# Two late head groups' first weight-fold product in fp16 halves, one more output bank and new instruction orders, in an eight-core gated two-layer block

## The chip, the cores and the metric

One Trainium2 chip, 8 cores. Every core runs the same program on its own eighth of the batch (8 sequences of 64 rows) with all the weights; nothing is exchanged. The metric is the device time of the slowest core, in microseconds (us).

## The reference, cut to what matters

The input x is 64 x 64 x 256, the context 64 x 64 x 64. Each of two layers adds a gated attention to x and then a gated feed-forward, both on the normalised x.

```python
x = x + tanh(g_xattn[0]) * xattn0(ln(x), ctx)   # 32 query heads of 8, 8 key heads
x = x + tanh(g_ffn[0])   * ffn0(ln(x))          # 8-bit activations, ternary weights
x = x + tanh(g_xattn[1]) * xattn1(ln(x), ctx)   # below
x = x + tanh(g_ffn[1])   * moe(ln(x))           # 8 experts of 176, two per row

# xattn1, 16 heads h
q_hk   = (xq @ Wq.T).reshape(b, s, H, K)                 # K = 128
q_big  = einsum('bshk,hkq->bshq', q_hk, w_kc_q)          # 192
q_r    = einsum('bshq,hqr->bhsr', q_big, W_qr)           # 64
k_r    = einsum('bld,hdr->bhlr', kv_rope, W_kr)
scores = einsum('bhsr,bhlr->bhsl', q_r, k_r)
...                                                      # softmax, values, Wo
```

The weights of xattn1 don't depend on x, so the kernel multiplies them together first: for each head A = Wq.T · (w_kc_q · W_qr · W_kr.T) and B = w_kc_kv · Wo.

## The kernel before, in words

**Tiles and stages.** A core has 512 rows, 4 tiles of 128 (two sequences each). Each tile goes through four stages: attention 0 (functions `a_...`), feed-forward 0 (`f_...`), attention 1 (`l_...`) and experts (`e_...`). Products that want fp32 precision are made of 16-bit halves: a high half, the rest as a low half, and three matmuls (high·high, high·low, low·high).

**The fold.** Beside attention 0 and the feed-forward runs the folding of the weights (`u_product`, `v_product`, `a_product`, `b_product`), in four groups g of four heads, all through PSUM bank 2 and so one after the other. u = w_kc_q·W_qr (L1046) is copied by ScalarE (`u_out`, L765); v = u·W_kr.T (L1054) is copied by ScalarE to `vsb` in fp32 (`v_out`, L769); A = Wq.T·v (`a_product`, L1064) is 8 fp32 matmuls of 128x128 by 128x64, and becomes the halves `wA` by `wa_high` (ScalarE, L774) and `wa_low` (VectorE, L1583); B (`b_product`, L1074) becomes `wB` by `wb_high` (L780) and `wb_low` (L1589). The weights of a group come by `head_query` and `head_out` (SyncE), into two alternating buffers, so groups 2 and 3 wait for the `wB` of groups 0 and 1; the expert weights wait for all four.

**What sets the order.** Every engine runs a hand-written list: `in_order` takes pairs of a function and a tuple of positions and issues the calls by position. A call that waits for a semaphore holds everything behind it on its engine. SyncE's list orders the loads: rows of x, keys, `early` (gates, identity matrices, masks), the three feed-forward weights w0, head groups, `late`, `halves` (selector tables for attention 1 and the experts, and the bf16 identity `idb`), rotary tables. `head_query` of groups 0 and 1 also waits until GpSimd has zeroed the block corners of its buffer (`zero_corners`).

**The start.** Normalisation of a tile: sums, moments, variance on VectorE, `rstd` (L213, L215) on GpSimd, `normalise` (L230) on ScalarE. ScalarE sums the absolute values of the three weights w0 (`absolute_sum`, L752), TensorE adds them up (`scale_sums`), and the ternary rounding follows. `a_qevac` (L823), `a_nmax` (L799) and `a_exps` (L809) are ScalarE's part of attention 0. `keep_warm` (L1032) is a 128x512 matmul that no one reads, placed 36 times in the first 59 positions of TensorE.

**The end.** `e_hid` (L1431) makes the hidden layer of a tile in three chunks, `e_spread` (L1453) the routing weights, `e_scale` (L1841), `e_high` (L969) and `e_low` (L686) the two halves, `e_outp` (L1471, L1474) the output, in bank 6 for each tile; `e_final` (L1848) adds it to x. So `e_outp` of a tile waits for `e_final` of the one before. `b2_rows` (L1605) are two copies that join the expert biases; `w1_low` (L1853) and `w2_low` (L1859) make the low halves of the expert weights.

## Time and profile before

| | us |
|---|---|
| median of 2 runs | 162.04 (161.31 to 162.77) |
| the profiled execution's own time | 159.92 |
| its span, core 7 (the slowest) | 158.1 |
| spans of the other cores | 155.0 to 157.6 (core 0: 157.1, core 2: 157.6) |
| TensorE busy, 1670 matmuls | 142.6 (90%) |
| VectorE busy | 113.9 (72%) |
| ScalarE busy | 113.6 (72%) |
| GpSimd busy | 90.6 (57%) |

The profile is one execution on the slowest core. Times count from the first instruction of that core (the span); the device time of the same execution has 1.8 us around it. PE is TensorE, PEld its weight loads, DVE VectorE, ACT ScalarE, POOL GpSimd, SPq SyncE's queue. Busy shares are means over four stages with different limits, so what a step is worth is read in its own stretch.

### The profile page before, as it was taken

How to read it: one execution, taken by the hardware profiler on the slowest of the kernel's cores; microseconds unless marked ns; L12 is line 12 of the kernel's file. 1: busy time of each engine (PE TensorE's matmuls, PEld its weight loads, DVE VectorE, ACT ScalarE, POOL GpSimd, SP SyncE). 2: the span in 40 equal slices, each digit the busy share in tenths (PEclk: the TensorE clock that was granted, in tenths of full speed). 3: DMA queues.
4: the chain of work that ended last, by engine and by line, in shares of the span. 5: the costliest groups of instructions: out<-in, count | busy, mean ns of one | idle time of the engine just before them, and what ended most of it. 6: DMA issues, size and time to landing. Idle time of an engine off the chain costs nothing.

```text
span 158.1 us, 4446 instructions; the slowest of 8 cores (155.0 to 158.1 us)
## 1 busy us (share of the span) xinstructions
PE 142.6 (90%) x1670; PEld 105.5 (67%) x1670; DVE 113.9 (72%) x274; ACT 113.6 (72%) x218; POOL 90.6 (57%) x167
## 2 busy tenths in 40 slices
PE   2794998998899999999997799999899999999983
PEld 0251545847645566868775567778489999999972
DVE  6695497979759969989784697937967777954331
ACT  3429699998999576776666998877749989546420
POOL 6616341683266697872637347686548477485750
PEclk9999599999999999999999999999999999999999
DMA  3999999991199990000399100000000000010000
GB/s 90 208 310 324 300 266 300 274 397 57 20 219 217 280 303 33 4 0 2 103 268 318 50 0 4 4 0 4 2 4 0 0 6 4 0 39 0 33 33 33
DMA packets 6948, 17.83 MB, mean 113 GB/s; under 512 B 2000, under 2 KB 3536, under 8 KB 6160
## 3 DMA queue, kind: packets, MB, share of 16 engines
q1 hardware_dynamic: 6928, 17.56, 38.3%
q8 instruction: 13, 0.21, 0.6%
q14 instruction: 7, 0.06, 0.1%
HBM read 17.00 MB, written 0.52 MB: 111 GB/s over the span
## 4 chain that ended last, share of the span: by engine, by line
PE 67%; ACT 11%; DVE 8%; DMA 6%; issue 5%; SPq 1%; DVEq 0%
PE bank L1431 9%; PE bank L1474 9%; DMA arena<-in_w 6%; PE bank L1259 6%; PE bank L1372 5%; PE bank L1201 4%; PE bank L1064 4%; PE bank L1307 3%; PE bank L1356 3%; PE bank L1046 3%; ACT arena L809 2%; PE bank L1074 2%; PE bank L1202 2%; PE bank L1228 2%; PE bank L1109 2%
## 5 line engine op out<-in xcount | busy, mean ns | idle before, releaser
L213 POOL TENSOR_TENSOR arena<-arena,half 128x1 f32<-128x1 f32 x16 | 10.7, 671 | 13.9 <-DVE arena L202 13.9
L1431 PE MATMUL bank<-arena,w1T 128*128 128x128 f16 x264 | 16.3, 219 | 0.0
L686 POOL TENSOR_TENSOR arena<-arena 128x512 f16<-128x512 f32 (+1 forms) x12 | 12.6, 1057 | 5.3 <-ACT arena L969 5.3
L1474 PE MATMUL bank<-w2T,arena 128*128 128x256 f16 x132 | 15.6, 272 | 0.0
L1431 PEld LDWEIGHTS bank<-arena,w1T 128*128 128x128 f16 x264 | 15.2, 98 | 0.1
L1626 DVE TENSOR_REDUCE arena<-bank 128x8 f32<-128x512 f32 x16 | 10.7, 686 | 5.8 <-PE bank L1109 5.8
L1032 PE MATMUL bank<-wA 128*128 128x512 f16 x36 | 11.6, 452 | 3.1 <-DVE wA L1540 3.1
L1259 PE MATMUL bank<-arena,wA 128*128 128x128 f16 x192 | 12.5, 220 | 1.5 <-issue 0.8
L1474 PEld LDWEIGHTS bank<-w2T,arena 128*128 128x128 f16 x132 | 12.7, 97 | 1.4
L1259 PEld LDWEIGHTS bank<-arena,wA 128*128 128x128 f16 x192 | 11.2, 98 | 2.9 <-issue 2.6
L957 ACT ACTIVATE arena<-bank,late 128x128 f32<-128x128 f32 x44 | 12.3, 387 | 0.3 <-PE bank L1431 0.3
L694 POOL TENSOR_TENSOR arena<-arena 128x512 f16<-128x512 f32 x8 | 9.6, 1208 | 5.2 <-ACT arena L921 5.2
L702 POOL TENSOR_TENSOR arena<-arena 128x512 f16<-128x512 f32 x8 | 8.7, 1098 | 6.6 <-ACT arena L903 6.4
L230 ACT ACTIVATE arena<-xs,arena 128x256 f32<-128x256 f32 x16 | 9.6, 601 | 3.9 <-POOL arena L215 3.7
L1841 DVE SCALAR_TENSOR_TENSOR arena<-arena,bank 128x512 f32<-128x512 f32 (+1 forms) x12 | 7.3, 640 | 6.3 <-PE bank L1453 6.2
L969 ACT ACTIVATE arena<-arena 128x512 f16<-128x512 f32 (+1 forms) x12 | 7.1, 624 | 6.2 <-DVE arena L1841 6.2
L1372 PE MATMUL bank<-wB,arena 128*128 128x256 f16 x96 | 11.3, 273 | 0.0
L809 ACT ACTIVATE arena<-bank 128x512 f32<-128x512 f32 x16 | 8.8, 603 | 1.4 <-PE bank L1133 1.4
L1372 PEld LDWEIGHTS bank<-wB,arena 128*128 128x128 f16 x96 | 9.1, 98 | 1.0
L1201 PE MATMUL bank<-wgv,arena 128*128 128x512 bf16 x32 | 9.5, 380 | 0.0
L1752 DVE SCALAR_TENSOR_TENSOR arena<-bank,arena 128x512 f16<-128x512 f32 x8 | 5.5, 687 | 4.8 <-ACT arena L879 4.7
L1109 PE MATMUL bank<-arena 128*128 128x256 f16 x32 | 6.5, 292 | 2.7 <-ACT arena L823 2.0
(206 smaller groups left out, 384.3 us busy)
## 6 DMA issues: line engine op xcount, KB each, us to landing
arena<-in_w SPq DMA_DIRECT2D x3, 1024.0 KB, 12.7
arena<-in_Wq SPq DMA_DIRECT2D x4, 512.0 KB, 9.3
arena<-in_Wo SPq DMA_DIRECT2D x4, 512.0 KB, 10.9
arena<-in_Cq SPq DMA_DIRECT2D x4, 384.0 KB, 9.0
arena<-in_w1T SPq DMA_DIRECT2D x1, 1408.0 KB, 9.7
arena<-in_w2T SPq DMA_DIRECT2D x1, 1408.0 KB, 12.5
halves<-in_halves SPq DMA_DIRECT2D x1, 1280.0 KB, 15.9
arena<-in_Dq SPq DMA_DIRECT2D x4, 192.0 KB, 8.5
```

The lines of the kernel that those rows point to most:

```text
L213: g.tensor_tensor(ln.rs[:, p, :], ln.ve[:, p, :], half[:, :], ALU.pow).then_inc(ln.rstd, 1)
L686: g.tensor_tensor(hs[:, p, 1, part], hf[:, p, part], hs[:, p, 0, part], ALU.subtract).then_inc(e_hs, 1)
L809: a.activation(PT1[:, p, j], bank[4 + j % 2][:, :], ACT.Exp, scale=8.0 ** -0.5 / (S_Q * S_K)).then_inc(a_exp, 1)
L957: last = a.activation(sh4[:, p, j * P:(j + 1) * P], bank[HID4[(p + c) % 2]][:, (j - j0) * P:(j - j0 + 1) * P], ACT.Silu, bias=b1c[:, j:j + ...
L1032: pe.matmul(bank[2][:, :], warm[:, 0:P], warm, start=True, stop=True)
L1109: last = pe.matmul(bank[MAX1[j % 2 if t < 2 else 0]][:, h * 4 * SEQ:(h + 1) * 4 * SEQ], qM[:, p, b, h, 2 * gp:2 * gp + 2, :].rearrange("p ...
L1201: pe.matmul(dst, xqT[:, p, c, :], wgv[:, c, cols], start=(c == 0), stop=False)
L1259: last = pe.matmul(bank[1][:, k * P:(k + 1) * P], wA[:, wp, c, pair * P:(pair + 1) * P], xT3[:, p, xp, c, :], start=(n == 0), stop=(n == 5))
L1372: last = pe.matmul(bank[7][:, 0:D], cT[:, p, cp, k, :], wB[:, wp, k, :], start=(k == 0 and n == 0), stop=(k == PAIRS1 - 1 and n == 2))
L1431: last = pe.matmul(bank[HID4[(p + c) % 2]][:, (j - j0) * P:(j - j0 + 1) * P], w1T[:, wp, k, j * P:(j + 1) * P], xT4[:, p, xp, k, :], start ...
L1474: last = pe.matmul(bank[6][:, 0:D], hs[:, p, hp, j * P:(j + 1) * P], w2T[:, wp, j, :], start=False, stop=(j == EB - 1 and n == 2))
L1626: v.tensor_reduce(mx1[:, p, gp, 8 * b:8 * b + 8], bank[MAX1[j % 2 if t < 2 else 0]][:, :].rearrange("p (k n) -> p k n", k=8), AX.X, ALU.ma ...
```

## The change

1. For groups 2 and 3 (`WHOLE` = 2 groups stay as they were) A is made in fp16 halves. `wq_high` (ScalarE) and `wq_low` (VectorE, two operations) split Wq: the high half goes to `wqh`, which is the part of `wB` that only group 3 fills later, the low half into every second 16-bit word of the fp32 tile itself. `v_out` and the new `v_low` (VectorE) split v. `a_prods` then has 24 fp16 matmuls in place of 8 of fp32.
2. Tile 3's output goes to bank 7 (`OUT4`), and its `e_outp` waits for `e_cte` instead of `e_final`.
3. Tile 0's first normalisation is one VectorE operation (`a_normalise`), without the shift.
4. `idb` moves from `halves` to `early`, and some waits for `halves` go; the counter of `b2_rows` is merged into another.
5. The order lists of all engines and of the loads are new.

```diff
+WHOLE = 2
+S_Q1 = 2.0 ** 6
+S_V1 = 2.0 ** 9
...
+        vhalf = vsb.rearrange("p h i -> p (h i)").bitcast(F16).rearrange("p (w h i) -> p w h i", w=2, h=GROUP)
+        wqh = wB[:, :, 6:8, :]
...
+        OUT4 = [6, 6, 6, 7]
...
+            return wq_in[:, p].rearrange("p h n -> p (h n)").bitcast(F16).rearrange("p (n two) -> p n two", two=2)[:, :, 0].rearrange("p (h n) -> p h n", h=GROUP)
...
             in_order(
                 (rows_in, (0, 1, 3)),
-                (keys_in, (2, 6)),
+                (keys_in, (2, 5)),
                 (early_in, (4,)),
-                (weights_in, (5, 8, 9)),
+                (weights_in, (6, 8, 9)),
                 (context_in, (7,)),
-                (head_query, (10, 13, 18, 22)),
-                (head_out, (11, 14, 20, 23)),
+                (head_query, (10, 14, 20, 22)),
+                (head_out, (11, 16, 18, 21)),
                 (late_in, (12,)),
-                (halves_in, (15,)),
-                (tables_in, (16,)),
-                (bias_in, (17,)),
-                (rope_swapped, (19,)),
-                (rope_keys, (21,)),
+                (tables_in, (13,)),
+                (rope_swapped, (15,)),
+                (rope_keys, (17,)),
+                (bias_in, (19,)),
+                (halves_in, (23,)),
...
-                (zero_corners, (0, 11)),
-                (bias_zero, (1,)),
-                (rstd(g, ln1), (2, 3, 5, 6)),
-                (a_qnlow, (4, 9, 13)),
-                (zero_values, (7,)),
...
+                (bias_zero, (0,)),
+                (rstd(g, ln1), (1, 2, 3, 4)),
+                (a_qnlow, (5, 9, 15)),
+                (zero_values, (6,)),
+                (zero_corners, (7, 8)),
...
+                    a.activation(vhalf[:, 0], src, ACT.Copy, scale=S_V1).then_inc(m_ve, 1)
+
+            def wq_high(n, p):
+
+                g = WHOLE + n
+                a.wait_ge(m_ldw[g % 2], 48 * (g // 2 + 1))
+                if n:
+                    a.wait_ge(m_a, g)
+                a.activation(wqh, wq_in[:, g % 2].rearrange("p (w k) n -> p w k n", w=2), ACT.Copy, scale=S_Q1).then_inc(m_wq, 1)
...
-                (normalise(a, ln1, a_qh), (0, 1, 7, 10)),
-                (k_high, (2, 8)),
-                (a_qevac, (3, 6)),
+                (k_high, (0, 5)),
+                (a_qevac, (1, 7)),
+                (normalise(a, ln1, a_qh, 1), (2, 3, 9)),
                 (gates, (4,)),
-                (absolute_sum, (5, 15, 16)),
-                (a_nmax, (9, 17, 28, 39)),
...
+                (absolute_sum, (6, 13, 15)),
+                (a_nmax, (8, 17, 26, 38)),
...
+                (wq_high, (54, 67)),
...
+            def a_prods(g, p):
+
+                pe.wait_ge(m_ve, g + 1 if g < WHOLE else 2 * (g + 1) - WHOLE)
                 pe.wait_ge(m_ldw[p], 48 * (g // 2 + 1))
+                if g >= WHOLE:
+                    pe.wait_ge(m_wq, 2 * (g - WHOLE) + 2)
                 for c in range(2):
                     for h in range(GROUP):
...
+                        dst = bank[2][:, (c * GROUP + h) * CD:(c * GROUP + h + 1) * CD]
+                        if g < WHOLE:
+                            last = pe.matmul(dst, wq_in[:, p, h, c * P:(c + 1) * P], vsb[:, h, :], start=True, stop=True)
+                        else:
+                            for n, (w, part) in enumerate(((wqh[:, h // 2, h % 2, :], 0), (wqh[:, h // 2, h % 2, :], 1), (query_low(p)[:, h], 0))):
+                                last = pe.matmul(dst, w[:, c * P:(c + 1) * P], vhalf[:, part, h, :], start=(n == 0), stop=(n == 2))
...
-                    if t and c == 0:
+                    if c == 0 and 0 < t < TILES - 1:
                         pe.wait_ge(e_x, t)
+                    elif c == 0 and t:
+                        pe.wait_ge(e_cte, TILES)
...
-                (v_product, (67, 86, 114, 129)),
-                (a_outT, (68, 87, 96, 106)),
-                (a_product, (69, 93, 116, 131)),
-                (b_product, (75, 102, 122, 141)),
...
+                (v_product, (64, 86, 114, 130)),
+                (a_outT, (66, 84, 96, 105)),
+                (a_prods, (70, 93, 121, 136)),
+                (b_product, (77, 104, 124, 141)),
...
-                (e_spread(0), (210, 221, 233, 240)),
-                (e_spread(1), (212, 222, 234, 243)),
-                (e_spread(2), (215, 229, 239, 245)),
-                (e_outp(0), (223, 232, 241, 246)),
-                (e_outp(1), (226, 235, 242, 247)),
-                (e_outp(2), (227, 236, 244, 248)))
...
+                (e_spread(0), (210, 215, 231, 240)),
+                (e_spread(1), (211, 220, 232, 242)),
+                (e_spread(2), (214, 227, 239, 243)),
+                (e_outp(0), (218, 235, 241, 246)),
+                (e_outp(1), (225, 236, 244, 247)),
+                (e_outp(2), (226, 237, 245, 248)))
...
+                for w in range(2):
+                    heads = slice(2 * w, 2 * w + 2)
+                    last = v.scalar_tensor_tensor(query_low(g % 2)[:, heads], wq_in[:, g % 2, heads], S_Q1, wqh[:, w], ALU.mult, ALU.subtract)
+                last.then_inc(m_wq, 1)
...
+                v.wait_ge(m_ve, WHOLE + 2 * n + 1)
+                v.scalar_tensor_tensor(vhalf[:, 1], bank[2][:, 0:GROUP * CD].rearrange("p (h i) -> p h i", h=GROUP), S_V1, vhalf[:, 0],
+                                       ALU.mult, ALU.subtract).then_inc(m_ve, 1)
...
+                v.tensor_scalar(dst, src, ln1.mv[:, 0, 0:1], ln1.rs[:, 0, :], ALU.subtract, ALU.mult).then_inc(ln1.xn, 1)
...
-                (a_final, (39, 52, 62, 70)),
...
-                (wa_low, (42, 60, 84, 102)),
...
+                (a_final, (41, 52, 61, 70)),
...
+                (wa_low, (43, 62, 87, 108)),
...
+                (wq_low, (83, 103)),
+                (v_low, (84, 102)),
...
-                (b2_rows, (158,)),
...
-                (w2_low, (182, 187)),
...
+                (b2_rows, (146,)),
...
+                (w2_low, (162, 177)),
```

## Rows read from the trace of the kernel before

**Rows 1.** Page, the span in 40 slices of 3.95 us: granted clock, GB/s

```profile
PEclk9999599999999999999999999999999999999999
GB/s 90 208 310 324 300 266 300 274 397 57 20 219 217 280 303 33 4 0 2 103 268 318 50 0 4 4 0 4 2 4 0 0 6 4 0 39 0 33 33 33
```

**Rows 2.** Busy time of each engine by stretch

```profile
48.00:56.00 8.00, 8.00 (x59) 5.07 (x58) 7.45 (x25) 5.96 (x11) 5.64 (x16) 1.00 0.93 253
56.00:64.00 8.00, 8.00 (x74) 5.06 (x74) 6.61 (x18) 5.54 (x11) 6.51 (x12) 1.00 0.45 146
64.00:72.00 8.00, 8.00 (x79) 6.54 (x78) 7.03 (x16) 6.16 (x12) 5.86 (x9) 1.00 0.01 2
72.00:80.00 8.00, 7.79 (x104) 6.04 (x102) 6.71 (x16) 4.70 (x9) 4.39 (x6) 1.00 0.30 94
```

**Rows 3.** Timeline of ScalarE: start, length, line, count, idle before

```profile
12.25 1.91 ACT L752 ACTIVATE wgv<-arena 128x2048 bf16<-128x2048 f32 x1 [2.22 <-DMA arena<-in_w]
...
15.06 0.60 ACT L230 ACTIVATE arena<-xs,arena 128x256 f32<-128x256 f32 x1
...
16.39 1.01 ACT L799 ACTIVATE arena<-bank 16x1024 f16<-16x1024 f32 x1 [0.23 <-PE bank L1121]
```

**Rows 4.** Timeline of TensorE near 15 us

```profile
15.21 0.39 PE L1109 MATMUL bank<-arena 128*128 128x256 f16 x2 [2.02 <-ACT arena L823]
```

**Rows 5.** Loads of the feed-forward weights, line L405

```profile
L405 SPq DMA_DIRECT2D arena<-in_w x3: 429/757/1144, 3.0 to 5.8; - x3
...
DMA to landing us min/median/max: 9.2/12.7/15.3
```

**Rows 6.** First fold product and last residual, core 0, then core 7

```profile
L1046 PE MATMUL bank<-arena x64: 271/273/323, 25.8 to 61.4; 96*64 96x128 f32 x64
L1848 DVE SCALAR_TENSOR_TENSOR xs<-bank,g3s,xs x4: 479/482/483, 138.7 to 154.5; 128x256 f32<-128x256 f32 x4
...
L1046 PE MATMUL bank<-arena x64: 270/273/324, 27.1 to 62.7; 96*64 96x128 f32 x64
L1848 DVE SCALAR_TENSOR_TENSOR xs<-bank,g3s,xs x4: 478/482/485, 139.7 to 155.5; 128x256 f32<-128x256 f32 x4
```

**Rows 7.** Chain that ended last: start, us, engine, line, matmuls

```profile
54.68 0.22 PE bank L1202
...
54.90 1.82 PE bank L1064 x16
...
57.54 0.45 PE bank L1216 x8
...
93.20 0.23 PE bank L1309 x8
```

**Rows 8.** Lengths of single operations, VectorE and ScalarE

```profile
L1853 DVE SCALAR_TENSOR_TENSOR w1T<-arena,w1T x2: 1618/1622/1626, 90.3 to 99.5; 128x1408 f16<-128x1408 f32 x2
...
L1841 DVE SCALAR_TENSOR_TENSOR arena<-arena,bank 128x512 f32<-128x512 f32 x8 | 5.2, 685 | 5.4 <-PE bank L1453 5.4
...
L787 ACT ACTIVATE w1T<-arena 128x1408 f16<-128x1408 f32 x2 | 2.7, 1361 | 0.0
```

**Rows 9.** Timeline of VectorE near 46 us

```profile
45.36 0.69 DVE L1583 SCALAR_TENSOR_TENSOR wA<-bank,wA 128x512 f16<-128x512 f32 x1 [2.83 <-ACT wA L774]
...
46.29 0.35 DVE L1645 RECIPROCAL arena<-bank 128x32 f32<-128x32 f32 x1
46.67 0.43 DVE L1648 TENSOR_TENSOR arena<-bank,arena 128x256 f32<-128x256 f32 x1
47.14 0.48 DVE L1650 SCALAR_TENSOR_TENSOR xs<-arena,gT,xs 128x256 f32<-128x256 f32 x1
```

**Rows 10.** Timelines at the end, GpSimd, then TensorE

```profile
149.34 1.09 POOL L686 TENSOR_TENSOR arena<-arena 128x512 f16<-128x512 f32 x1 [0.43 <-ACT arena L969]
...
151.56 0.27 PE L1471 MATMUL bank<-b2s,arena 96*128 96x256 bf16 x1 [0.50 <-DVE xs L1848]
```

**Rows 11.** Timeline of GpSimd near 100 us

```profile
100.02 2.04 POOL L694 TENSOR_TENSOR arena<-arena 128x512 f16<-128x512 f32 x1 [1.32 <-ACT arena L921]
```

More of the change, by code:

```diff
@@ L216, in rstd, with normalise, f @@
             return f
-        def normalise(a, ln, read):
-            def f(t, p):
+        def normalise(a, ln, read, first=0):
+            def f(n, p):
+                t = n + first
+                p = t % 2
+                if first and n == 0:
+                    a.wait_ge(ln.xn, ln.base + first)
                 if t >= 2:
@@ new lines, in _ @@
+                (a_qnlow, (5, 9, 15)),
+                (zero_values, (6,)),
+                (zero_corners, (7, 8)),
+                (a_values, (10, 12, 19, 25)),
+                (a_keys_late, (11, 16)),
+                (zero_blocks, (13, 14, 32, 44)),
+                (bias_scale, (17,)),
+                (bias_parts, (18, 21, 23)),
+                (rstd(g, ln2), (20, 28, 30, 37)),
+                (router_weights, (24,)),
+                (f_rparts, (26, 31, 35, 39)),
+                (f_xbias, (27, 34, 40, 48)),
@@ L728, in _ @@
+                (l_keys, (29, 22, 33)),
+                (f_round, (36, 38, 42, 47)),
+                (rstd(g, ln3), (41, 43, 46, 53)),
+                (l_values, (49, 45, 50)),
+                (b2_scale, (51,)),
+                (b2_parts, (52, 54, 59)),
+                (l_plow(0), (55, 57, 62, 66)),
+                (l_plow(1), (56, 58, 63, 67)),
                 (l_clow(0), (60, 64, 70, 72)),
                 (l_clow(1), (61, 65, 71, 73)),
-                (rstd(g, ln4), (68, 69, 75, 76)),
@@ new lines, in _ @@
+                (a_exps(3), (14, 24, 35, 44)),
+                (a_oevac, (16, 31, 39, 47)),
+                (u_out, (18, 33, 53, 69)),
+                (v_out, (21, 36, 59, 71)),
+                (ternary_out, (22, 27, 37)),
+                (wa_high, (25, 42, 63, 77)),
+                (wb_high, (28, 48, 65, 80)),
+                (normalise(a, ln2, f_tr), (32, 45, 49, 64)),
+                (f_xevac, (46, 52, 58, 70)),
+                (f_silu(0), (50, 56, 61, 73)),
+                (f_silu(1), (51, 57, 62, 74)),
@@ L1470, in f @@
                     if c == 0:
-                        pe.matmul(bank[6][:, 0:D], cT16[0:3 * GATES, p], b2s[:, 0, :], start=True, stop=False)
+                        pe.matmul(bank[OUT4[t]][:, 0:D], cT16[0:3 * GATES, p], b2s[:, 0, :], start=True, stop=False)
                     for j in range(j0, j1):
                         for n, (hp, wp) in enumerate(((0, 0), (0, 1), (1, 0))):
-                            last = pe.matmul(bank[6][:, 0:D], hs[:, p, hp, j * P:(j + 1) * P], w2T[:, wp, j, :],
+                            last = pe.matmul(bank[OUT4[t]][:, 0:D], hs[:, p, hp, j * P:(j + 1) * P], w2T[:, wp, j, :],
                                              start=False, stop=(j == EB - 1 and n == 2))
@@ L1604, in b2_rows, with a_normalise @@
                     rows = slice(GATES * n, GATES * n + GATES)
-                    v.tensor_copy(b2s[rows, 0, :], b2s[rows, n, :]).then_inc(b2_joined, 1)
+                    v.tensor_copy(b2s[rows, 0, :], b2s[rows, n, :]).then_inc(b2_done, 1)
+            def a_normalise():
+                v.wait_ge(ln1.rstd, 1)
+                dst = ln1.out[:, 0, :].rearrange("n (g k i) -> n k g i", k=8, g=4)
+                src = xs[:, 0, :].rearrange("n (k g i) -> n k g i", k=8, g=4)
+                v.tensor_scalar(dst, src, ln1.mv[:, 0, 0:1], ln1.rs[:, 0, :], ALU.subtract, ALU.mult).then_inc(ln1.xn, 1)
             def a_qhigh(t, p):
@@ new lines, in _ @@
+                (l_rsum(1), (139, 149, 161, 170)),
+                (l_rsum(2), (140, 150, 163, 172)),
+                (w1_low, (142, 152)),
+                (l_context(0), (144, 153, 167, 175)),
+                (b2_rows, (146,)),
+                (l_context(1), (151, 156, 173, 178)),
+                (l_final, (157, 165, 180, 183)),
+                (sums4, (158, 166, 182, 184)),
+                (moments4, (160, 169, 185, 186)),
+                (w2_low, (162, 177)),
+                (variance4, (164, 171, 187, 188)),
```

325 lines of the change are left out of this document (146 added, 179 removed).

## The prediction, made before the changed kernel was run

> **What bounds the kernel now.** I read the 40 slices of the page first, then the busy time by stretch, the chain of waits, the order on each engine at the places the diff touches, and the same rows on other cores. The kernel is held by a different thing in each stage. In the slices of the page [rows 1] the granted clock is full but for one, near 18 us, where it is the lower level (1.2 of 2.4 GHz), on this core alone. By stretch [rows 2], from 48 to 80 us TensorE is busy 8.00+8.00+8.00+7.79 = 31.8 of 32 us, but VectorE 7.45+6.61+7.03+6.71 = 27.8 of 32: the second stage (feed-forward plus weight folding) is TensorE's, with VectorE close behind. ScalarE has 22.4 of 32 there. Before that, ScalarE is the bound: it stands until 12.25 us for the first feed-forward weights (2.22 us idle) and behind that wait lie the steps that tile 1 and tile 0 need [rows 3]. From 120 us TensorE is full to the end; its one idle spot there, before the last output product, comes under C.
>
> My sum is made against the profiled execution's own 159.92 us (its span of 158.1 us and 1.8 us around it). The median of the runs shown, 162.04 us, is 1.3% above that; I take what I subtract from the one off the other.
>
> **A. The first 27 us.** On ScalarE the normalisation of tile 2 and the second key conversion move in front of the wait for the weights. They stood between 15.06 and 16.39 us [rows 3], so the copy of the negative maxima (L799) can come 1.3 us earlier. Tile 0's normalisation goes to VectorE (one operation in place of two steps of GpSimd and one of ScalarE); the transposes behind it wait for the identity matrix anyway, so I give it nothing; if that cover went, half a microsecond either way. Against the 1.3 us stand two things. The second keys (192 KB) are now queued ahead of the first weights, which landed at 12.2 us; at the 310 GB/s of the third slice [rows 1] that is 0 to 0.6 us, I take 0.3. And seven idle matmuls of 0.22 us now stand before the third scores of tile 0 (1.5 us, where 0.7 us of other work stood): 0.7 us. What is late next is the sum of absolute values of the third weight, which landed at 5.8+15.3 = 21.1 us [rows 5]. So on a core with an even clock the lead is 1.3-0.3-0.7 = 0.3 us (-0.6 to 1.3). On core 7, the slowest, the lower clock cost more: its first fold matmuls start at 27.1 us, those of core 0 at 25.8 [rows 6]. TensorE had sat idle 2.02 us before the clock fell [rows 4]; the new order shortens or fills that gap. I count half of the 1.3 us, 0.7. Lead at 27 us: 1.0 us (-0.6 to 2.6).
>
> How much of a lead reaches the end, these rows show by nature: core 0 leads by 1.3 us at the first fold and by 155.5-154.5 = 1.0 us at the last residual [rows 6], 77%. Other cores kept less, so I take 60% for a lead of the start. Term A: 1.0 x 0.6 = 0.6 us.
>
> On SyncE the loads of the first head group wait for the zeroed corners, which GpSimd now does after all four rstd steps of tiles 0 to 3 and the value zeroing: some 6 us later by my count of the operations ahead. Behind it are head_out(0), late, tables and the second group. The three feed-forward weights ahead of them keep the queues full until 21 us [rows 5], so the group should still land by 23 us, when it is first used about 25: nothing; 1.5 us if the queues run dry. The selector tables (halves) move to the end of the list, behind the fourth group; they are first needed past 80 us.
>
> **B. The fold in halves.** Now a group's first folded product is 16 matmul records (8 of fp32, two each) in 1.82 us, 114 ns each [rows 7]. It becomes 24 fp16 matmuls of 128x128 by 128x64. The nearest row is the broadcast of the maxima (L1309), with just this shape and 16-bit weights: 8 in 0.23 us, 29 ns each. Sixteen cost 0.46 us. Eight read the low half out of the fp32 tile with a step of two; the feed-forward transposes (L1216) read weights with such a step at 128 columns, 8 in 0.45 us, 56 ns each. So these eight cost 0.23 to 0.45 us; I take 0.34. A group: 0.80 us, saved 1.0 us; two groups 2.0 us (1.8 to 2.2; 0.9 if all 24 took 56 ns). The Trainium skill, page "TensorE: Matmul & The Clock Gate", section "Weight-path perf modes", has the fast weight load hold for 128 weights that are not fp32, packed or with a step; by it the eight would be 29 ns too and the saving 2.2 us. No row here shows a step at 64 columns.
>
> Added on VectorE per group: wq_low, two operations of 128x512 with two SBUF inputs, and v_low, one of 128x256 out of PSUM. 128x1408 with two SBUF inputs took 1.62 us and 128x512 with one PSUM input 0.69 [rows 8]; by length the first gives 0.59 for 512 columns. 128x256 out of PSUM took 0.43 [rows 9]. So 2 x 0.59 + 0.4 = 1.6 us, at most 1.8. Two groups: 3.1 us, as operations overlap a little (3.0 to 3.6). Added on ScalarE: 128x1024, 1.0 us each (1.36 us for 1408 columns [rows 8]), under 9.6 us of slack in the stretch: nothing. One thing is taken out of VectorE's full time: the attention result of tile 2 now stands ahead of wa_low(1), before which VectorE sat 2.83 us idle [rows 9]; its three operations (0.35, 0.43, 0.48) fill 1.25 us of that. VectorE then has 27.8+3.1-1.25 = 29.65 us to do in this stretch, TensorE 31.8-2.0 = 29.8. Both bounds meet. If VectorE can be used to the full, the stretch gets 2.0 us shorter; if it reaches only the 93% of its busiest 8 us [rows 2], it takes 31.9 us and nothing is gained. I take 1.1 us. Of this, 0.7 reaches the end (it enters later than A's lead): term B 0.8 us. If no idle time of VectorE can be used, it is a loss of 3.1-1.25 = 1.85 us.
>
> **C. The last bank.** The last output product had to wait until VectorE had read bank 6: TensorE idle 0.50 us before 151.56 [rows 10]. With bank 7 it waits for nothing; the scaled halves of tile 3 are there, the first low half being done at 149.34+1.09 = 150.43 us, and the later spreads move ahead of tile 2's output. Nothing follows that could take it back: 0.5 us (0.4 to 0.8).
>
> **D. The other orders, 76 to 120 us.** b2_rows, two small copies, leaves a place just ahead of a residual; that residual's matmuls had ended only shortly before: 0.2 us at most. w2_low (1.75 and 1.5 us) moves ahead of the last recips, under the 24 output matmuls of 2.6 us; uncovered it would cost up to 0.9. The first expert products can fill short gaps of TensorE near 113 us. Together I take 0.3 us (-0.9 to 0.8). The feed-forward, latent query and expert orders that are merely permuted I set to zero, with half a microsecond either way.
>
> Sum: 0.6+0.8+0.5+0.3 = 2.2 us. 159.92-2.2 = 157.7 us for an execution like the profiled one, **162.04-2.2 = 159.8 us** by the medians.
>
> **Rivals.** *Everything passes:* the lead of 2.4 us at 0.77, 2.2 us of the fold at 0.77, 0.5 and 0.6: 1.8+1.7+0.5+0.6 = 4.6 us, 157.4 us. For it: TensorE is full where the fold is cut. Against: VectorE has no room left.
> *GpSimd is held by the new operations:* while VectorE ran the second w1_low (from 99.5 us, 1.62 us [rows 8], two SBUF inputs), a GpSimd subtraction that began at 100.02 took 2.04 us [rows 11], where one of the same shape takes 1.09 [rows 10]. wq_low is of that kind, and the rounding of the feed-forward on GpSimd lies in tile 2's and 3's chain; w2_low comes under the context's low halves. It turns B into 0.1 (0.8 less 1.0 x 0.7) and D into -0.3: 0.6+0.1+0.5-0.3 = 0.9 us, 161.1 us. The Trainium skill's "GPSIMD Engine Reference", section "1. Specifications", names that contention for VectorE instructions with two SBUF inputs; the row agrees.
> *Slower: TensorE stands before the fourth group's a_prods.* For that group VectorE does v_low first and wq_low behind it, 1.6 us between v_out and the product. In TensorE's queue 3 feed-forward products (three matmuls of 0.22 us) and 10 transposes (0.056 us), 2.5 us in all [rows 7], cover v_out's 0.4, the 1.6 and little more. It decides from the point where VectorE comes to v_low over 0.5 us late; then what is queued behind, the last value product and tile 2's output, stands too, and VectorE's added time comes out in full: 1.85+1.2 (GpSimd held) = 3.05 at 0.77 = 2.35 us lost, less C's 0.5: 163.9 us. For it: VectorE at 88% in that stretch. Against: its idle gaps there.
> *No lead at the start* (the fillers and the later weights eat it, the clock dips again): 0.8+0.5-0.6x0.6 = 0.9 us with D at zero, 161.1 us.
>
> **Chances.** Forecast 0.45, everything passes 0.15, GpSimd held 0.22, slower 0.10, no lead 0.08. My range is 156.3 to 163.4 us: it reaches past the fastest case by the dispersion of the runs and nearly to the slower one. Over 2% (3.24 us), about what a measurement of this kernel tells from no change: faster 0.32 (all of the second case and the better third of the forecast), slower 0.05 (half of the slower case), the same 0.63.
>
> **What would show it.** Right: a_prods of groups 2 and 3 at about 0.8 us each; no idle time before the last output product; L799 first at about 15.3 us; VectorE at 92% or more from 48 to 80 us. A stretch before the latent stage no shorter than now, with VectorE full, makes B wrong; idle time before a_prods of the fourth group is the slower rival; GpSimd operations near 2 us beside wq_low the second. A start that is 2 us earlier on all cores makes A too small. I am wrong altogether if the time falls by more than 5 us or rises.

## The result, and the profile after

The changed kernel takes 164.4 us (median of 11 runs, 163.4 to 174.7), the kernel before, on the same chips, 161.5 us (median of 10). The ratio is 1.017, with a 95% interval from 1.012 to 1.022: 2.7 us slower. Whether the loss is over 2% the interval leaves open. The ratios, here and below, leave out executions in which one half of the chip was slowed as a whole or that took over 1.5% more than the fastest, and the medians do not. I had forecast 2.2 us faster and a range that ended at 163.4 us. The profiled execution took 165.7 us.

The spans of the eight cores come first. The columns are the span and the mean granted clock.

```profile
core 0: 163.9 us, clock 0.988
core 1: 158.5 us, clock 1.000
core 2: 163.5 us, clock 0.989
core 3: 158.8 us, clock 0.999
...
core 6: 161.7 us, clock 0.979
core 7: 156.8 us, clock 1.000
```

There are two losses. Cores with an even clock take 156.8 to 158.8 us, where they took 155.0 to 157.6 before. And three cores lie 3 to 5 us above these, with a clock that is down somewhere; they set the time. The page of core 0 shows where (granted clock, then GB/s, in 40 slices, as in [rows 1]):

```profile
PEclk9999999999999999999997899999999999999999
...
GB/s 80 215 335 320 282 297 276 306 134 146 160 156 35 256 278 199 0 2 0 176 262 271 3 4 0 4 0 6 0 4 0 4 2 0 4 6 32 32 35 33
```

The clock falls in the slices 22 and 23 (86 to 94 us), right behind three slices with 176 to 271 GB/s: the expert weights. TensorE's timeline of core 0 there:

```profile
84.61 0.45 PE L1291 MATMUL bank<-arena,wA 128*128 128x128 f16 x5 [0.25 <-DVE arena L1807]
88.11 2.00 PE L1291 MATMUL bank<-arena,wA 128*128 128x128 f16 x19 [3.05 <-issue]
```

In the middle of one `l_query` call, after 5 of 24 matmuls that wait for nothing, TensorE stands for 3.05 us. "issue" means that no semaphore held it. Core 2 has 2.8 us of this, core 6 1.7, core 4 0.3. The same thing was in the trace of before, and the prediction passes over it; core 0 there, with TensorE's busy sums up to the pause of each kernel (PE and PEld with their counts):

```profile
84.86 0.34 PE L1259 MATMUL bank<-arena,wA 128*128 128x128 f16 x3 [1.04 <-issue]
...
0.00:84.50 84.50, 75.03 (x689) 48.47 (x689) 67.55 (x162) 63.82 (x102) 47.75 (x100) 1.00 0.67 195
```

```profile
0.00:86.50 86.50, 73.98 (x689) 46.57 (x690) 70.24 (x170) 64.90 (x104) 50.32 (x103) 1.00 0.64 187
```

The pause begins after 689 matmuls in both kernels (685 and 686 on core 2, whose traces lack a few), though the order differs and other work stands there. It is so on every core that pauses (cores 0, 2 and 7 before, 0, 2 and 6 after; with the sequencer's own records this is TensorE's record 1467, as the expectations below call it). A place that is bound to the number of an instruction, not to what it does, points to the instruction stream. The DMA queue "instruction" has packets of 16 KB, 14 of them here (13 before). The trace has their times; with no other traffic one starts every 220 to 300 records:

```
kernel, core     loads issued   fetches 4, 5 and 6 start      pause
before, 3        73.6           63.5   79.6   87.0            none
before, 0        74.5           63.2   82.1   88.7            1.04
after,  7        74.7           62.8   79.6   85.2            none
after,  0        77.0           65.2   85.2   89.3            3.05
```

The fourth fetch starts at record 959, so the fifth (the "sixth" of an expectation below) is due some 260 records on, near 1220 by this estimate (in after_split2, below, where the second load comes 8 us later, it starts at records 1254 to 1337). TensorE is at 1221 at 76.98 us on core 0; the loads of 2 x 1408 KB are issued at 77.01 and 77.46. The fetch starts only at 85.2 us, takes 1.6 us, and TensorE resumes at 88.11. On all six cores of the two kernels with 0.8 us of pause or more, TensorE resumes 1.1 to 1.6 us after the fetch has ended. This is theory F: the fetch waits in the DMA queues behind the expert loads, and TensorE uses up its stock.

What the change does to it can be read from the same traces. The loads are issued at TensorE's record 1188 to 1191 before and 1218 to 1222 after, on every core, and record 1467 follows 9.1 us later before and 7.9 us after, on the cores without a pause. So the fetch has 1.2 us less to arrive. How long it waits differs from core to core: 5.3 to 8.7 us before, 1.4 to 8.2 us after. In that time the queues move 1.1 to 1.9 MB, about one of the two loads, on all cores but core 5 of the changed kernel, where the fetch waits only 1.4 us. In both kernels the cores with 7.4 us or more are those three that pause for 0.8 us or more.

The lines that answer to those of before, on core 7, the slowest of before but the fastest of the changed kernel (compare [rows 2], [rows 7] and [rows 10]):

```profile
48.00:56.00 8.00, 7.30 (x57) 4.09 (x55) 7.50 (x19) 7.12 (x15) 4.42 (x10) 1.00 0.81 189
56.00:64.00 8.00, 7.27 (x85) 4.93 (x83) 7.68 (x23) 6.11 (x12) 4.54 (x12) 1.00 0.67 205
64.00:72.00 8.00, 7.86 (x92) 5.63 (x91) 7.05 (x17) 5.06 (x9) 3.57 (x6) 1.00 0.00 1
72.00:80.00 8.00, 7.18 (x109) 5.83 (x106) 7.51 (x17) 4.63 (x9) 5.91 (x8) 1.00 0.57 185
```

```profile
66.95 0.22 PE L1099 MATMUL bank<-arena,wB 128*128 128x64 f16 x2
...
67.57 0.23 PE L1099 MATMUL bank<-arena,wB 128*128 128x64 f16 x2
67.63 0.19 PE L1099 MATMUL bank<-arena 128*128 128x64 f16 x1
67.66 0.59 PE L1234 MATMUL bank<-wgv,arena 128*128 128x512 bf16 x2
...
147.98 2.45 PE L1506 MATMUL bank<-w2T,arena 128*128 128x256 f16 x21
150.27 0.27 PE L1503 MATMUL bank<-b2s,arena 96*128 96x256 bf16 x1
```

`a_prods` is 24 matmuls in 67.66 - 66.95 = 0.71 us, where 1.82 stood. TensorE is busy 29.61 of 32 us (31.8 before), VectorE 29.74 (27.8): the two sums that I had forecast as 29.8 and 29.65. These windows are cut by time and hold other work in each kernel, so the agreement is no proof of a gain. Before the last output product TensorE no longer waits.

### The profile page after: what moved, and what is told of

The parts are those of the page before. It is cut to its first block, busy times and chain, and to the rows that moved or that the text cites. A ratio compares the mean times of both kernels' runs of the same rounds, so it can differ in the third digit from the quotient of the medians.

```text
span 163.9 us, 4487 instructions; the slowest of 8 cores (156.8 to 163.9 us)
## 1 busy us (share of the span) xinstructions
PE 144.1 (88%) x1686; PEld 104.8 (64%) x1686; DVE 115.6 (71%) x281; ACT 114.0 (70%) x219; POOL 90.8 (55%) x167
## 4 chain that ended last, share of the span: by engine, by line
PE 60%; DVE 12%; ACT 11%; issue 8%; DMA 4%; POOL 3%; SPq 1%; POOLq 0%; DVEq 0%; ACTq 0%
PE bank L1461 9%; PE bank L1506 9%; PE bank L1291 7%; PE bank L1404 5%; DMA xs<-in_x 4%; PE bank L1060 4%; DVE arena L1681 3%; PE bank L1388 3%; PE bank L1339 3%; PE bank L1260 2%; ACT wgv L775 2%; ACT arena L906 2%; PE bank L1234 2%; ACT arena L836 2%; PE bank L1483 2%
## 5 line engine op out<-in xcount | busy, mean ns | idle before, releaser
L216 POOL TENSOR_TENSOR arena<-arena,half 128x1 f32<-128x1 f32 x16 | 10.2, 640 | 17.1 <-DVE arena L205 16.6
L1060 PE MATMUL bank<-wA 128*128 128x512 f16 x36 | 12.9, 488 | 4.3 <-DVE wA L1572 4.3
L717 POOL TENSOR_TENSOR arena<-arena 128x512 f16<-128x512 f32 x8 | 10.3, 1296 | 11.2 <-ACT arena L930 11.0
L1291 PE MATMUL bank<-arena,wA 128*128 128x128 f16 x192 | 13.2, 226 | 3.6 <-issue 3.1
L1461 PE MATMUL bank<-arena,w1T 128*128 128x128 f16 x264 | 16.4, 219 | 0.0
L1506 PE MATMUL bank<-w2T,arena 128*128 128x256 f16 x132 | 15.3, 272 | 0.0
L1291 PEld LDWEIGHTS bank<-arena,wA 128*128 128x128 f16 x192 | 11.9, 101 | 4.9 <-issue 4.7
L701 POOL TENSOR_TENSOR arena<-arena 128x512 f16<-128x512 f32 (+1 forms) x12 | 11.9, 1016 | 4.5 <-ACT arena L996 4.5
L709 POOL TENSOR_TENSOR arena<-arena 128x512 f16<-128x512 f32 x8 | 8.9, 1128 | 8.0 <-ACT arena L948 8.0
L237 ACT ACTIVATE arena<-xs,arena 128x256 f32<-128x256 f32 x15 | 8.8, 598 | 2.2 <-POOL arena L218 2.1
L1060 PEld LDWEIGHTS bank<-wA 128*128 128x128 f16 x36 | 4.1, 118 | 9.0 <-DVE wA L1572 4.3
L906 ACT ACTIVATE arena<-bank 128x512 f16<-128x512 f32 x8 | 4.7, 591 | 6.2 <-PE bank L1341 5.1
```

The source lines that it names most:

```text
L216: g.tensor_tensor(ln.rs[:, p, :], ln.ve[:, p, :], half[:, :], ALU.pow).then_inc(ln.rstd, 1)
L701: g.tensor_tensor(hs[:, p, 1, part], hf[:, p, part], hs[:, p, 0, part], ALU.subtract).then_inc(e_hs, 1)
L717: g.tensor_tensor(PT3[:, p, 1, b], PTf[:, b], PT3[:, p, 0, b], ALU.subtract).then_inc(l_pl, 1)
L1060: pe.matmul(bank[2][:, :], warm[:, 0:P], warm, start=True, stop=True)
L1291: last = pe.matmul(bank[1][:, k * P:(k + 1) * P], wA[:, wp, c, pair * P:(pair + 1) * P], xT3[:, p, xp, c, :], start=(n == 0), stop=(n == 5))
L1461: last = pe.matmul(bank[HID4[(p + c) % 2]][:, (j - j0) * P:(j - j0 + 1) * P], w1T[:, wp, k, j * P:(j + 1) * P], xT4[:, p, xp, k, :], start ...
```

## The experiments

Sixteen kernels, in four groups; each group has its own runs of the kernel before beside it (the row `before` is the second group's). "Even cores" is the median span of all the cores, over all runs of a kernel, whose clock was 0.997 or more; "clock down" counts those of 0.992 or less.

```
                    median   ratio (95%)             even cores   clock down
before              161.3                            156.0        60 of 232
after               164.4    1.017 (1.012 to 1.022)  158.0        23 of 96
after_split2        161.0    1.000 (0.996 to 1.003)  157.8         3 of 96
before_split2       160.2    0.995 (0.991 to 1.000)  155.9        19 of 96
before_bank         160.0    0.991 (0.986 to 0.995)  155.7        13 of 96
after_late_order    159.2    0.987 (0.981 to 0.993)  156.6         2 of 48
late_loads_back     162.5    1.008 (1.003 to 1.012)  156.4        17 of 96
late_whole          160.5    0.997 (0.993 to 1.001)  157.6         0 of 96
late_qnlow          158.9    0.987 (0.981 to 0.992)  155.8         0 of 48
```

**First group: the loads taken apart.** The edit, in the changed kernel and in the one before:

```diff
 def expert_weights(k, p):
+    sp.wait_ge(*((f_ht, TILES) if k == 0 else (l_qa, TILES + 1)))
```

> The changed kernel, with the two expert weight loads (w1T, w2T) taken apart: SyncE issues w1T only when the transposes of the last feed-forward tile are done (f_ht = 4, about 1 us later than now), w2T only when the fifth latent query product is done (l_qa = 5, some 6 us later). Theory F (TensorE runs out of instructions, because the fetch of its next 16 KB waits behind the two loads in the DMA queues): the pause of 1.7 to 3.1 us after TensorE's record 1467 (cores 0, 2, 6) is gone on all cores, the clock stays at 2.4 GHz behind it, the slowest core's span falls from 163.9 to about 159, the time to 160.5 to 161.5 us, a ratio of 0.995 to 1.005 to the kernel before. Rival (the pause and the lower clock come from the new order of TensorE's work): nothing changes, 164 us.

> The kernel before, with the same two waits at the expert weight loads. Theory F: the pauses of 0.8 to 1.7 us after record 1467 (cores 0, 2, 7) are gone; since these cores set the time in part of the runs, 0.5 to 1.5 us less: 160.0 to 161.0 us. Rival: no change; if the later w2T came too late for its rounding on ScalarE and VectorE, 1 us slower.

Measured: 166.0 and 166.4 us, ratios 1.036 and 1.039, slower than anything expected. But the pause was gone on all 16 cores of the two profiles. What took its place was a wait that the edit passed over: `w1_high` waits for both loads (`ld_w1` = 32), and all of ScalarE stood behind it. Core 0 of before_split:

```profile
89.95 1.38 ACT L788 ACTIVATE w1T<-arena 128x1408 f16<-128x1408 f32 x1 [3.87 <-DMA arena<-in_w2T]
```

So F was right about the pause, and the edit was wrong. Two more ran with this edit in them, the first with

```diff
-WHOLE = 2
+WHOLE = 4        # and wq_high, wq_low, v_low out of the lists
```

> As after_split, but all four head groups fold in fp32 as before (no wq_high, wq_low, v_low; a_prods of groups 2 and 3 take 1.8 us each again), everything else in the changed order. It asks what the halves are worth. Theory B1 (VectorE and the waits around the products hold this stage, the 2.0 us that TensorE saves are idle time): the same time as after_split within 0.5 us. Theory B2 (the halves help, the loss is elsewhere): 1 to 1.5 us slower than after_split. Theory B3 (VectorE's 3.1 us cost more than TensorE gains): 1 us or more faster than after_split.

It took 166.9 us, 0.9 more than after_split: a first sign that the halves are a gain. The other is the kernel before with these lists:

```diff
+(wq_high, (55, 65))
+(wq_low, (84, 100))
+(v_low, (85, 99))
-(a_product, (69, 93, 116, 131))
+(a_product, (69, 93, 120, 131))
```

> The kernel before with the two waits at the expert weight loads and the fold of the two late groups in halves, and nothing else of the change: wq_high, wq_low and v_low are set into the order of before, and the third group's product comes two steps later in TensorE's order. Theory B1: within 0.5 us of before_split. Theory B2: 1 to 1.5 us faster than before_split, about 159 us. Theory B3: 1 us or more slower than before_split.

173.2 us. In the order of before TensorE stood 3.4 us for `v_low` and 2.0 for `wq_low` (core 6). That is the mechanism of my slower rival, in another order: the halves gain only where VectorE reaches them in time.

**Second group: the same with the waits set right.**

```diff
 def expert_weights(k, p):
+    sp.wait_ge(*((f_ht, TILES) if k == 0 else (l_qa, TILES + 1)))
+    if k:
+        sp.wait_ge(ld_w1, 16)
 def w1_high(c, p):
-        a.wait_ge(ld_w1, 32)
+        a.wait_ge(ld_w1, 16)
 def w2_high(c, p):
+    if c == 0:
+        a.wait_ge(ld_w1, 32)
```

> As after_split, but each rounding waits for its own load: w1_high for w1T (ld_w1 = 16, SyncE lets w2T go only when w1T has landed), w2_high for both (32). In after_split w1_high stood 3.2 us for w2T and held all of ScalarE behind it. Theory F: with that wait gone the pause after TensorE's record 1467 stays away and nothing replaces it; spans near 158.5 us on all cores, clock 2.4 GHz, 160.5 to 161.5 us, ratio 0.995 to 1.01. Rival (TensorE's pause is only moved): 164 us as the changed kernel.

161.0 us, as F expects. The profiled cores lie between 157.0 and 158.2 us, and core 0 shows both stretches whole, below core 0 of the changed kernel:

```profile
80.00:88.00 8.00, 4.81 (x69) 3.64 (x66) 5.98 (x11) 5.37 (x9) 6.50 (x10) 1.00 0.99 291
88.00:96.00 8.00, 7.19 (x104) 5.35 (x104) 2.31 (x5) 3.88 (x7) 1.09 (x1) 0.79 0.13 51
```

```profile
80.00:88.00 8.00, 7.06 (x109) 5.56 (x104) 5.67 (x12) 7.17 (x14) 5.67 (x10) 1.00 0.63 195
88.00:96.00 8.00, 7.99 (x167) 5.60 (x165) 6.63 (x11) 6.70 (x11) 4.69 (x5) 1.00 0.33 109
```

The even cores hardly move (158.0 to 157.8): the edit takes away the pause and nothing else. It is worth 164.4 - 161.0 = 3.4 us by the medians, 1.7% or 2.7 us by the ratios.

> The kernel before with the same edit. Theory F: pauses after record 1467 gone, and ScalarE no longer waits for w2T at w1_high on the cores whose loads land late (core 0: 74.9 + 13.0 = 87.9 us); 0.5 to 2 us less than before, ratio 0.988 to 0.997. What is left between this and after_split2 is what the rest of the change costs: by the cores without a pause (155.0 to 157.6 before, 156.8 to 158.8 after) 1.5 us. Rival: no gain.

160.2 us, a ratio of 0.995 (0.991 to 1.000). The kernel before had the same fault, with pauses of 0.8 to 1.7 us; the change made it dearer, 3.4 us against 1.1. Nor is it all gone here. In this order the later loads still go at record 1226 to 1229 (1261 to 1265 in after_split2), the fetch still starts 2.9 to 6.7 us behind them, and core 7 still pauses:

```profile
84.96 0.34 PE L1264 MATMUL bank<-arena,wA 128*128 128x128 f16 x3 [0.85 <-issue]
```

> before_split2 with the last output product in bank 7 and nothing else of the change (part C alone). My forecast for C: TensorE's idle 0.50 us before the last output product is gone, 0.4 to 0.5 us less than before_split2. Rival: the last spread or a rounding on GpSimd holds it instead, no gain.

```diff
-pe.matmul(bank[6][:, 0:D], ...
+pe.matmul(bank[OUT4[t]][:, 0:D], ...        # OUT4 = [6, 6, 6, 7]
```

0.2 us by the medians and on the even cores, 0.3 us in the experts' stage by the traces (30.7 us against 31.0, below). That is a little under the forecast, and the medians alone could not show it, as each ratio's interval is 0.7 to 0.8 us wide to either side.

> after_split2 with the order of before restored, on GpSimd, ScalarE, TensorE and VectorE, among the operations of attention 1, the experts and the weight roundings that stand behind the last operation of the feed-forward on their engine (42, 82, 100 and 82 operations). Theory L (the new late orders cost, not the start or the fold: the last output product of attention 1 lies 3.0 us later on core 7 after than on core 3 before, of which 0.9 is there at the last feed-forward output): 1 to 2 us less than after_split2, 159 to 160 us. Rival (the late orders are neutral, the lag comes from what is upstream): within 0.5 us of after_split2.

An excerpt of the edit, on TensorE (attention 1, from position 150 on):

```diff
-(l_maxT, (150, 158, 168, 180)), (l_scores(0), (152, 161, 172, 182)), (l_sums, (160, 171, 184, 190))
+(l_maxT, (150, 155, 167, 180)), (l_scores(0), (152, 159, 171, 182)), (l_sums, (161, 172, 185, 190))
```

159.2 us, 1.8 less than after_split2 and faster than before by 1.3% (0.7 to 1.9%). To see where, I read TensorE's milestones on each of the eight profiled cores and took the medians: the start of the second `a_product` (or `a_prods`), by which the same calls have been made in every one of these orders, and the end of the last call of `f_outp`, `l_outp` and `e_outp`.

```
us, stage by stage     to product 1   feed-forward   attention 1   experts
before_split2          39.6           39.2           43.4          31.0
before_bank            39.3           39.2           43.4          30.7
after_split2           40.1           39.5           45.5          29.9
after_late_order       40.2           39.4           43.3          30.7
late_whole             40.2           40.9           43.3          30.7
```

The order of attention 1 costs 2.1 to 2.2 us in its own stage and gives back 0.8 in the next (of the 1.1 there, the bank has 0.3). But these two stages are not cut at the same work: 69 matmuls of the experts' `e_hid` stand ahead of the last `l_outp` of after_split2 and 51 in after_late_order, and the 18 take 1.0 us. So the order loses some 1.1 us in attention 1 and gains nothing among the experts; the two stages together are 1.4 us longer. VectorE and TensorE of after_split2, core 0, show two of the places:

```profile
95.32 1.41 DVE L1658 COPY b2s<-b2s 32x256 bf16<-32x256 bf16 x2
...
98.24 0.23 DVE L1834 SCALAR_TENSOR_TENSOR arena<-arena 128x64 f16<-128x64 f32 x1
```

```profile
98.52 0.41 PE L1376 MATMUL bank<-arena,halves 128*128 128x64 f16 x8 [0.58 <-DVE arena L1834]
...
110.41 0.41 PE L1376 MATMUL bank<-arena,halves 128*128 128x64 f16 x8 [0.60 <-DVE arena L1834]
```

The two "small copies" of `b2_rows` take 1.41 us, not 0.2, and stand one reduction ahead of the sums' reciprocals that TensorE waits for; before the second wait it is `w2_low`, 1.75 us from 107.57. One copy takes 0.22 us and the other, of the same shape, 1.1 to 1.2. Beside the long one GpSimd runs a subtraction, here

```profile
95.31 1.09 POOL L712 TENSOR_TENSOR arena<-arena 128x512 f16<-128x512 f32 x1 [0.41 <-ACT arena L953]
```

In six kernels on all their cores, 48 cases, the long copy ends 0.08 us after that subtraction. From 96 to 112 us TensorE is idle 1.42 us in after_split2 and 0.36 in after_late_order; from 78 to 128 us it is 3.24 and 2.22.

**Third group: pieces of order, spliced.** Here the start of the changed kernel, or its expert order, is set on top of other orders: each list is the changed kernel's up to `a_values` of tile 2 (GpSimd), `a_nmax` of tile 1 (ScalarE), `u_product` of group 0 (TensorE) and `ternary_round` of the second weight (VectorE), then the one of before. The fold is in fp32 in the first and the last.

> The kernel before (order, fp32 fold) with the split loads of before_split2 and bank 7, and of the change only the start: a_normalise, the early identity, the order of loads, and the order on GpSimd, ScalarE, TensorE and VectorE up to the first u_product. Theory S (the new start gives no lead on an even core, but TensorE is not idle 2 us near 15 us, so the clock does not fall there): cores with an even clock within 0.4 us of those of before_bank (155.7 us); a lower clock on at most 2 of 48 cores (before_bank: 13 of 96), so 158.3 to 159.3 us. My forecast for A read literally: 0.6 us less on every core and that too. Rival: the later first transposes (9.0 to 9.6 us in the changed start, 7.5 to 8.4 before) cost up to 1 us: 160.5 us.

163.4 us. The splice made a wait of its own; the columns are as in the other timelines, core 3 and then core 6:

```profile
34.49 0.38 PE L1147 MATMUL bank<-arena 128*128 128x256 f16 x2 [2.27 <-DVE arena L1685]
...
35.09 1.97 PE L1112 MATMUL bank<-arena 128*64 128x256 f32 x8
...
39.31 1.10 PE L1078 MATMUL bank<-arena 96*64 96x128 f32 x16
```

```profile
35.02 1.08 PE L1112 MATMUL bank<-arena 128*64 128x256 f32 x8
...
37.85 1.10 PE L1078 MATMUL bank<-arena 96*64 96x128 f32 x16
```

Behind the 2.3 us of idle time the clock fell to its lower level, 1.2 GHz, for 3.4 us on seven cores; eight matmuls took 1.97 us. Only core 6 kept 2.4 GHz, 1.08 us for the same eight, and reached the next `u_product` 1.5 us earlier. The run says nothing about the start, but prices such a fall. It fits the changed kernel: of the 5.4 us by which core 0 lies above core 1, whose clock is even, 0.8 were there before the pause (record 1467 would have come at 85.06 us against 84.22), 3.05 are the pause, and 1.5 are left for the lower clock behind it.

> start_only with the fold of the two late groups in halves, in the feed-forward order of before: wq_high ahead of u_out, wq_low behind f_xround, v_low behind f_value, the products two steps later on TensorE, so that none is asked for before VectorE has come to it. Theory V (VectorE has no room: it gets 3.1 us for 2.0 us of TensorE): 0 to 1 us slower than start_only. Theory T (TensorE bounds this stage): 1 to 1.5 us faster. In before_split_halves, with the roundings placed late, TensorE stood 5.4 us for them; here I expect under 1 us of such waits.

166.7 us, with the same wait at the start and 2.1 us for `wq_low` besides: inconclusive, asked again below.

> after_late_order with the changed kernel's order put back for the experts' operations and w2_high, w2_low, l_outp and l_final; the order of attention 1 stays that of before. It splits what after_late_order gained. Reading of the traces: from the last output product of attention 1 to the end the changed order takes 32.7 us, the order of before with bank 7 33.4 to 33.5; so 0.5 to 0.7 us less than after_late_order, 158.4 to 158.9 us, and the 2.1 us that attention 1 lost lie in its own order. Rival: the gain of the new expert order is only time that it catches up on work already done early, and vanishes here: 159.2 us.

> start_only with the changed kernel's order for the experts' operations, w2_high, w2_low, l_outp and l_final. If the expert order is worth 0.5 to 0.7 us by itself, 0.5 to 0.7 us less than start_only: 157.8 to 158.6 us, the fastest so far. Rival: equal to start_only.

168.9 us for late_exp_b and 173.3 us for start_exp_b. In both TensorE waits 3.0 us for two of ScalarE's normalisations and 1.6 us for a copy of the experts' transposes. My theory of a separable gain fell. My reading, which no run tests, is that the expert order lives on calls that the order of attention 1 has already made, as the 18 matmuls above.

**Fourth group: what was still open.**

> The changed kernel with one edit: both expert loads, still one behind the other, wait for f_ht = 4, so that they are issued 1.2 us later than now. In the changed kernel the sixth 16 KB instruction fetch is due near TensorE's record 1220, at the very moment when the loads are issued (core 0: record 1221 at 76.98 us, w1T at 77.01). Theory F in its sharp form (a fetch asked for before the loads is served at once, one asked for behind them waits for w1T): a delay of 1.2 us is enough, the pause after record 1467 is gone on all cores; 160.5 to 162 us. Rival F2 (any fetch in the time of the loads is late, whenever it was asked for): pauses at record 1467 or, where the next fetch is hit, near 1725: 163 to 166 us.

```diff
 def expert_weights(k, p):
+    sp.wait_ge(f_ht, TILES)
```

The sharp form of F holds: 1.2 us of delay were enough. The loads go at record 1261 to 1265, 2.0 us behind record 1220 on most cores and not 0.8, no core has a pause, and the fifth fetch starts at 75.8 to 79.6 us, at most 2.4 us behind the loads. But 163.5 us, not 160.5 to 162: `w2T` lands later too, and `w1_high` again holds ScalarE, here on core 6:

```profile
91.47 1.38 ACT L815 ACTIVATE w1T<-arena 128x1408 f16<-128x1408 f32 x1 [3.21 <-DMA arena<-in_w2T]
```

TensorE then waits 2.5 us, and the clock falls at 94.8 us on this core and at 94.0 on core 4. The second half of the repair, a wait of its own for each load, is as needed as the first.

> after_late_order (159.2 us) with the expert loads and their waits as in the changed kernel: of its two repairs only the order of attention 1 and the experts is left. Theory F: the pauses after record 1467 with the lower clock behind them are back, as both orders reach this record under the loads; about 3 us slower than after_late_order, 161.5 to 163 us. Rival (the order of attention 1 was what made the pause costly): 159 to 160 us.

162.5 us; the pauses are back on four cores (1.2 to 1.7 us) at the same record, and the even cores stay at 156.4. Two by two: the loads cost 3.4 us in one order and 3.3 in the other, the order 1.8 with one way of loading and 1.9 with the other. By the ratios it is 2.7 and 3.3 us for the loads, 2.0 and 1.5 for the order. As far as intervals of 0.6 to 1.0 us to either side can tell, the two add up and neither needs the other.

> after_late_order with all four groups folded in fp32. The halves by themselves: by after_split against after_split_whole, both with a wait of 3 us behind them, they gave 0.9 us (166.0 against 166.9). Theory B2: 0.9 to 1.5 us slower than after_late_order on cores with an even clock (156.6 us there), 160 to 160.7 us. Rival B1: equal.

The halves are worth 1.3 us by the medians, 1.0 on even cores, 1.5 in the table of stages. VectorE from 48 to 80 us goes from 25.69 to 29.77 us of 32 (core 0 of each), TensorE from 30.09 to 29.45, and the stage still gets shorter.

> after_late_order with one operation moved: on VectorE a_qnlow of tile 0 (the low half that its transposes wait for) ahead of k_low, behind which it waited for the keys. The first transposes then begin when the identity is there, near 8.3 us rather than 9.0 to 10; if the start was late for this reason, the first u_product comes 0.5 us earlier and the time falls by 0.3 to 0.5 us, to 158.8. Rival (the ternary weights and their loads set u_product, not tile 0): no change.

```diff
 (a_qhigh, (8, 19, 25, 28))
-(k_low, (10, 27))
-(a_qnlow, (13,))
+(k_low, (11, 27))
+(a_qnlow, (9,))
```

The even cores gain 0.8 us (156.6 to 155.8), the medians 0.3. In the profile the first transposes start at 8.6 us instead of 9.2 and the first `u_product` at 24.7 instead of 25.1 (medians of the cores). This is the fastest version by its median, 158.9 us: faster than before by 1.3% (0.8 to 1.9%) and than the changed kernel by 5.5 us. The ratio of after_late_order is 0.987 too, so the whole times alone do not tell the two apart; the start and the even cores do.

## Why the prediction was wrong

It was wrong in direction, and no rival of mine named the cause. By its steps:

**What was not in it: the instruction fetch.** 3.4 us, shown by after_split2, after_held and late_loads_back; since the same repair, though not whole there, gives 1.1 us in the kernel before, at most 2.3 of the 2.7 us lost are the change's own part of this fault. The sum held no term for it: I had priced every edit by the engine that it uses. What the change did was to take 1.2 us from the time between the issue of the loads and record 1467. The halves are the likely source, though no run has them against the undivided loads: they add 16 matmuls, with their weight loads 32 records, ahead of the place, and with the fold back in fp32 (late_whole) the loads go 32 records earlier than in after_late_order. The end of the fold (`wb_low` of group 3, which lets the loads go) also came later in time, by 2.5 us on cores 0 and 2. Why a fetch waits 8 us on one core and 5 on another stays open. The trace of before held the warning: one "issue" wait of 1.04 us on core 0, 1.67 on core 2, in the middle of a call.

**A.** I gave 1.0 us of lead at 27 us. The first `a_nmax`, which I wanted near 15.3 us, comes at 16.2 against 16.4 (medians of the eight cores of each first profile). The first `u_product` comes at 25.5 against 25.8, and at 25.1 against 25.8 in after_split2 and before_split2, and even that is bought: three calls, `a_trans` of tile 3 and two of the scores, now stand behind it. At the next product, with the same calls made, the changed start is late: 40.5 against 39.5 us in the first profiles, 40.1 against 39.6 in the second pair. The step that failed is "the transposes wait for the identity matrix anyway, so I give it nothing". On VectorE `a_qnlow` went behind `k_low`, which waits for keys:

```profile
7.84 0.68 DVE L1587 SCALAR_TENSOR_TENSOR keys<-arena,keys 32x512 f16<-32x512 f32 x1 [2.16 <-ACT keys L761]
...
9.46 0.41 DVE L1672 TENSOR_TENSOR arena<-arena 128x256 f16<-128x256 f32 x1
```

(Core 0.) late_qnlow gives 0.4 us of this back. The other half of A held as far as counts can show: the clock is down on 3 of 96 core spans instead of 19 (after_split2 against before_split2). Only in the profiles is the place known, and there it fell near 15.6 us on one core of before_split2, and in after_split2 on none before the last 3 us.

**B.** Right in its mechanism, and too small: I gave 0.8 us, measured are 1.0 to 1.3 at the end. VectorE's part was dearer than my 1.6 us a group: the two operations of `wq_low` took 1.36 us and `v_low` 0.43 (core 7 of the changed kernel). The 93% at which I let VectorE stop was the soft spot; it reached 29.77 / 32 = 93% and TensorE's saving came out all the same. The eight matmuls with a step took 30 ns each, not the 43 that I chose: the Trainium skill, "TensorE: Matmul & The Clock Gate", section "Weight-path perf modes", has the fast load hold with a step, and here the trace agrees. But the orders of attention 0 and the feed-forward around the fold, which "I set to zero", cost 1.7 us (40.9 us of late_whole against 39.2 of before_bank) and ate more than the halves gave. They may be the price of the gain: in the order of before the halves made TensorE wait (before_split_halves).

**C.** Right in its mechanism, as the idle time is gone; 0.2 to 0.3 us, where I gave 0.5 and 0.4 at least.

**D.** This is the term with the wrong sign. I gave 0.3 us of gain; the orders of attention 1 and the experts cost 1.4 us by the stages, 1.8 by the medians. "Two small copies, 0.2 us at most" was a guess with no row behind it: they took 1.33 us in the trace of before (core 7) and 1.41 here, one of them beside a GpSimd subtraction; and I had costed `w2_low` uncovered at 0.9 but let it be hidden.

**The rivals.** "TensorE stands before the fourth group's a_prods" did not happen. No GpSimd operation ran beside `wq_low` on any core. GpSimd was held elsewhere, and not by the new operations of the fold: a step of rstd at 8.86 us on core 7 took 1.57 us, where it takes 0.55, beside VectorE's 128x1024 product of two SBUF inputs at 8.80.

## What to carry to other kernels

Look for "issue" waits in the middle of a call, on every core, before pricing a change: a pause that sits at one instruction number in two different orders points to the instruction stream, which here waited behind bulk loads. It paid here to issue the large loads apart, each with a consumer that waits only for what it reads, and to look at which instruction each is issued. And where an order is permuted, a milestone is only comparable if the same calls stand ahead of it, and each moved instruction needs a row for its duration and for what runs beside it, however small it looks.

## What the runs showed of the hardware

A 16 KB instruction fetch of TensorE that by its record number came due when 2.8 MB of loads were issued started 8.2 us after them on cores 0 and 2 of the changed kernel, 4.4 to 7.4 us on five cores and 1.4 us on core 5. With the loads 1.2 us later it started at most 2.4 us after them. Two copies of 32x256 bf16 on VectorE took 0.22 us for the one and 1.1 to 1.2 us for the other, beside which GpSimd ran a subtraction of 128x512, and the long one ended 0.08 us after that subtraction in all 48 cases. And a wait of 2.3 us on TensorE was followed by 3.4 us at 1.2 GHz on seven of eight cores.
